# Convolution scans with linear attention: low parts in halves, affine and residual one pass later, outputs in one bank, and another order in the tail

## What was changed

- Low part: VectorE makes it in two halves at the end of the pass (chunk 3) and no longer in one piece at chunk 2; the high part on ScalarE moves from chunk 1 to chunk 2. TensorE waits for the half that it needs.
- The affine of the second norm (ScalarE) moves from the end of pass b into chunk 0 of pass b+1, and the residual (GpSimd) with it, ahead of `normalise_units`.
- Output chunks all go through `out_ps` (one of them was in `small_ps`); chunks 2 and 3 are issued after the queries and after the denominators of chunk 0.
- The statistics of the output are taken two chunks at a time; the small steps 4 and 5 move to new places in chunk 3.
- Tail: the sums go to another bank, the affine of image B-2 comes between two PSUM copies, the scale of the last image comes ahead of three of the four residual pieces, and its shift is computed on VectorE.

```diff
 def low_of(eng, b, par):
-    eng.tensor_tensor(split[:, par, 1], yn[:, par], split[:, par, 0], ALU.subtract).then_inc(low_part, 1)
+    for n in (slice(0, NW // 2), slice(NW // 2, NW)):
+        eng.tensor_tensor(split[:, par, 1, n], yn[:, par, n], split[:, par, 0, n],
+                          ALU.subtract).then_inc(low_part, 1)
...
 # GpSimd, iteration
+    if has_finished(b):
+        finish(b - 1, 1 - par)            # the residual, one pass later
     if prev:
         normalise_units(b, par, 0)
     if pp:
         scale_and_shift(b, par)
     if prev:
         normalise_units(b, par, 1)
-    if pp:
-        ... the residual of image b - 2
 # GpSimd, tail
     pool.wait_ge(tail_read, 6)
     scale_and_shift(B, 0)
-    for q in range(3):
+    residual(0)
+    pool.wait_ge(tail_read, 8)
+    scale_of_output(B + 1, 1)
+    for q in (1, 2, 3):
         residual(q)
-    pool.wait_ge(tail_read, 8)
-    scale_and_shift(B + 1, 1)
-    residual(3)
 # TensorE
 def output(c, cpar, i):
-    at_least(pe, proj_read, NCHUNK * c + (0, 0, 1, 3)[i])
+    at_least(pe, proj_read, NCHUNK * c + i)
 def iteration(b, par, cur, prev, pp):
     for i in range(4):
         if cur:
             token_major(b, par, i)
             keys(b, par, i)
-        if i == 0 and pp:
-            output(b - 2, par, 2)
         if i < 2 and prev:
             small(b, 2 * i)
         if cur and i == 3:
             gather(b, 2)
+        if i == 3 and pp:
+            small(b, 4)
         if cur:
             queries(b, par, i)
         if i == 0 and pp:
-            output(b - 2, par, 3)
+            output(b - 2, par, 2)
         ...
         if i < 2 and prev:
             denominators(b, par, i)
-        if i == 2 and pp:
-            small(b, 4)
-        if i == 3 and pp:
-            small(b, 5)
+        if i == 0 and pp:
+            output(b - 2, par, 3)
         if i == 3 and prev:
             output(b - 1, 1 - par, 0)
+        if i == 3 and pp:
+            small(b, 5)
         if cur and i == 3:
             gather(b, 3)
         if i == 3 and prev:
-            at_least(pe, small_read, small_step(b, 5 if pp else 3))
             output(b - 1, 1 - par, 1)
 # VectorE, iteration
-        if i == 1 and pp:
-            output_stats(b, par)
+        if i in (1, 2) and pp:
+            output_stats(b, par, i - 1)
...
-        if i == 2 and has_next(b, cur):
+        if i == 3 and has_next(b, cur):
             low_of(dve, b + 1, 1 - par)
 # ScalarE, iteration
         if i == 0 and pp:
-            collect(b - 2, par, (3,))
-        if i == 1 and has_next(b, cur):
+            collect(b - 2, par, (2, 3))
+        if i == 0 and has_finished(b):
+            affine(b - 1, 1 - par, slice(0, J))
+        if i == 2 and has_next(b, cur):
             high_of(b + 1, 1 - par)
     if prev:
         collect(b - 1, 1 - par, (0, 1))
-    if pp and not (isinstance(b, int) and b == B - 1):
-        affine(b, par, slice(0, J))
 # ScalarE, tail
     for i in range(NCHUNK):
         act.activation(proj[:, 1, chunk_of(i)], last_ps[i][:, :], ACT.Copy).then_inc(last_read, 1)
-    for rows in HALVES:
-        affine(B, 0, rows)
+        if i == 1:
+            for rows in HALVES:
+                affine(B, 0, rows)
```

More of the change, by code:

```diff
@@ L104, in build @@
         key_ps, tok_ps, acc_ps, query_ps, small_ps, out_ps = bank[0:2], bank[2], bank[3], bank[4:6], bank[6], bank[7]
-        proj_ps = (out_ps, small_ps, out_ps, out_ps)
         conv_rows = [[c[:, 0:GB * J].rearrange("p (b j) -> p b j", b=GB) for c in conv[g]] for g in range(GROUPS)]
@@ L211, in build @@
         last_stated = sem("last_stated")
-        last_out, last_read, last_sum, last_affine, last_ready = (sem("last_out"), sem("last_read"), sem("last_sum"),
-                                                                  sem("last_affine"), sem("last_ready"))
+        last_out, last_read, last_sum, last_affine = (sem("last_out"), sem("last_read"), sem("last_sum"),
+                                                      sem("last_affine"))
+        last_ready = [sem(f"last_ready{h}") for h in range(2)]
         proj_done, proj_read = sem("proj_done"), sem("proj_read")
@@ L257, in low_of, with has_finished @@
             at_least(eng, high_part, b + 1)
-            eng.tensor_tensor(split[:, par, 1], yn[:, par], split[:, par, 0], ALU.subtract).then_inc(low_part, 1)
+            for n in (slice(0, NW // 2), slice(NW // 2, NW)):
+                eng.tensor_tensor(split[:, par, 1, n], yn[:, par, n], split[:, par, 0, n],
+                                  ALU.subtract).then_inc(low_part, 1)
         def batches(eng, body):
-            for b in (0, 1):
-                body(b, b % 2, True, b >= 1, False)
+            for b in (0, 1, 2):
+                body(b, b % 2, True, b >= 1, b >= 2)
             with eng.Fori(0, (B - 4) // 2) as n:
                 for i in range(2):
-                    body(n * 2 + (2 + i), i, True, True, True)
-            for b in (B - 2, B - 1):
-                body(b, b % 2, True, True, True)
+                    body(n * 2 + (3 + i), 1 - i, True, True, True)
+            body(B - 1, 1, True, True, True)
+        def has_finished(b):
+            return not isinstance(b, int) or b > 2
         def one_head(m, h):
@@ L358, in _ @@
             for h, rows in enumerate(HALVES):
-                sp.wait_ge(last_ready, h + 1)
+                sp.wait_ge(last_ready[h], 1)
                 store(B - 1, rows, fin_tail[:, 1], (0,))
@@ L396, in normalise_units, with scale_of_output @@
                                             ALU.mult).then_inc(normed, 1)
-            def scale_and_shift(b, par):
+            def scale_of_output(b, par):
                 nc.gpsimd.tensor_tensor(scale2[:, par:par + 1], dev2[:, 1:2], half[:, 0:1], ALU.pow)\
@@ L404, in scale_and_shift @@
                                         ALU.mult).then_inc(scale_ready, 1)
+            def scale_and_shift(b, par):
+                scale_of_output(b, par)
                 at_least(pool, scale_ready, 2 * b)
@@ L408, in scale_and_shift, with finish @@
                                         norm[:, 3:4], ALU.mult, ALU.add).then_inc(affine_ready, 1)
+            def finish(b, par):
+                at_least(pool, affine_done, b - 1)
+                at_least(pool, stored, b * 32 - 63)
+                nc.gpsimd.tensor_tensor(
+                    fin[:, :, :].rearrange("p j w -> p w j"),
+                    proj[:, par, :].rearrange("p (w j) -> p w j", j=J),
+                    cols[:, :, bass.ds(b - 2, 1), :].rearrange("p w o j -> p w (o j)"), ALU.add)\
+                    .then_inc(fin_ready, 1)
             def iteration(b, par, cur, prev, pp):
+                if has_finished(b):
+                    finish(b - 1, 1 - par)
                 if prev:
@@ L419, in iteration @@
                     normalise_units(b, par, 1)
-                if pp:
[L422 to L428, removed]
             batches(pool, iteration)
+            finish(B - 1, 1)
             def residual(q):
@@ L497, in token_major @@
                     pe.wait_ge(first_low, i + 1)
-                elif first or i == 0:
-                    at_least(pe, low_part, b + 1)
+                elif first:
+                    pe.wait_ge(low_part, 1)
+                elif i % 2 == 0:
+                    at_least(pe, low_part, b * 2 + i // 2)
                 at_least(pe, tok_ready, 4 * b + i)
@@ L551, in gather, with sums @@
                 last.then_inc(acc_used, 1)
-            def sums():
+            def sums(to):
                 for d in range(2):
-                    nc.tensor.matmul(small_ps[:, 0:P], acc_s[:, d * P:(d + 1) * P], part[:, :],
+                    nc.tensor.matmul(to[:, 0:P], acc_s[:, d * P:(d + 1) * P], part[:, :],
                                      start=d == 0, stop=d == 1)
-                return nc.tensor.matmul(small_ps[:, P:2 * P], w_v[:, :], acc_g[:, :], start=True, stop=True)
+                return nc.tensor.matmul(to[:, P:2 * P], w_v[:, :], acc_g[:, :], start=True, stop=True)
             def group_sums(v):
@@ L567, in small @@
                 if n == 0:
-                    at_least(pe, proj_read, NCHUNK * (b - 2) + 2)
-                if n == 0:
                     at_least(pe, acc_read, b)
-                    last = sums()
+                    last = sums(small_ps)
                 if n == 2:
@@ L591, in output @@
             def output(c, cpar, i):
-                at_least(pe, proj_read, NCHUNK * c + (0, 0, 1, 3)[i])
+                at_least(pe, proj_read, NCHUNK * c + i)
                 at_least(pe, normed, UNITS * c + 2 * i + 2)
                 for d in range(2):
-                    last = nc.tensor.matmul(proj_ps[i][d * C:(d + 1) * C, :], mix[:, :],
+                    last = nc.tensor.matmul(out_ps[d * C:(d + 1) * C, :], mix[:, :],
                                             qp[:, cpar, 2 * i + d, :], start=True, stop=True)
@@ L675, in last_output @@
                 last.then_inc(last_out, 1)
```

(61 more changed lines are left out.)

## The program it belongs to

```python
def step(prev, cur):                       # four scans: down, up, right, left
    new = cur + relu(row_conv(prev, K))    # 9 taps, 64 -> 64 channels
    return new, new

xn  = group_norm(x, gn1_w, gn1_b)          # 32 groups
q, k, v = split(conv1x1(xn, w_qkv))        # 4 heads of 32
q, k = elu(q) + 1, elu(k) + 1
k_sum, kv = k.sum(tokens), einsum('bhnd,bhne->bhde', k, v)
o   = einsum('bhnd,bhde->bhne', q, kv) / (einsum('bhnd,bhd->bhn', q, k_sum) + 1e-6)
out = group_norm(conv1x1(o, w_out), gn2_w, gn2_b) + x
```

## Baseline

| | |
|---|---|
| time, median of 3 | 705.79 us (705.42 to 707.0) |
| profiled execution: its own time, its span | 706.54 us, 704.7 us |
| TensorE busy in the span | 636.4 us (90%) |
| VectorE | 570.4 us (81%) |
| ScalarE | 462.6 us (66%) |
| GpSimd | 140.8 us (20%) |
| DMA, packets and bytes | 63611, 43.27 MB |

### Its profile

How to read it: one execution, slowest core, us unless ns; L and a number is a source line. 1 busy time by engine, 2 the same in 40 slices (tenths; PEclk the granted TensorE clock), 3 DMA queues, 4 the chain that set the end, 5 groups by cost and what they waited for, 6 DMA issues and landing times.

```text
span 704.7 us, 27312 instructions
## 1 busy us (share of the span) xinstructions
PE 636.4 (90%) x10484; PEld 538.4 (76%) x10484; DVE 570.4 (81%) x1943; ACT 462.6 (66%) x1061; POOL 140.8 (20%) x115
## 2 busy tenths in 40 slices
PE   4999999999999899999999999698888898898960
PEld 4899999898888899999999999556454464554530
DVE  4899998888888798989999999897595686785682
ACT  3555666999999666666666666574666676676531
POOL 0023000000000000000000000000627658549363
PEclk9999999999999999999999999889999999999995
DMA  9999850000000000000000000002342835835756
GB/s 175 203 201 198 166 108 1 1 0 0 0 0 0 1 2 0 0 0 0 1 1 0 0 0 0 0 2 60 71 106 57 171 85 104 178 74 122 159 87 120
DMA packets 63611, 43.27 MB, mean 61 GB/s; under 512 B 42000, under 2 KB 56144, under 8 KB 63568
## 3 DMA queue, kind: packets, MB, share of 16 engines
q1 hardware_dynamic: 60272, 41.89, 30.1%
q10 hardware_dynamic: 3296, 0.82, 0.6%
HBM read 33.39 MB, written 9.31 MB: 61 GB/s over the span
## 4 chain that ended last, share of the span: by engine, by line
DVE 31%; PE 26%; issue 17%; POOL 12%; ACT 7%; DMA 3%; DVEq 1%; ACTq 1%; POOLq 0%; SPq 0%
PE bank L468 20%; DVE scan_rows L735 9%; POOL rows_h L395 9%; DVE parts L721 8%; DVE parts L735 7%; DVE fin L794 3%; ACT cols_w L1077 3%; POOL fin L424 2%; DMA rows_h<-bounce 2%; ACT parts L1061 2%; DVEq L735 1%; PE bank L597 1%; DMA yn<-L_conv_k_td 1%; PE bank L518 1%; PE bank L544 1%
## 5 line engine op out<-in xcount | busy, mean ns | idle before, releaser
L468 PE MATMUL bank<-parts 128*128 128x124 f16 (+2 forms) x7560 | 433.5, 219 | 16.1 <-DVE parts L236 8.7
L468 PEld LDWEIGHTS bank<-parts 128*128 128x128 f16 x7560 | 417.7, 98 | 31.8 <-issue 12.0
L1061 ACT ACTIVATE parts<-parts 128x128 f16<-128x128 f16 x508 | 157.1, 309 | 125.9 <-DVE parts L735 104.3
L721 DVE TENSOR_TENSOR parts<-scan_rows,parts 128x128 f16<-128x128 f32 x508 | 149.4, 294 | 14.2
L735 DVE SCALAR_TENSOR_TENSOR parts<-bank,cols_w 128x128 f16<-128x128 f32 x378 | 109.5, 290 | 19.9 <-PE bank L468 4.7
L735 DVE SCALAR_TENSOR_TENSOR scan_rows<-bank,cols_w 128x128 f32<-128x128 f32 x378 | 105.7, 280 | 0.1
L395 POOL TENSOR_TENSOR rows_h<-rows_h 128x512 f32<-128x512 f32 x56 | 81.9, 1495 | 73.4 <-DMA rows_h<-bounce 73.4
L384 POOL TENSOR_TENSOR scale<-dev,half 128x2 f32<-128x2 f32 (+1 forms) x2 | 2.1, 1038 | 412.0 <-DVE dev L819 412.0
L1077 ACT ACTIVATE cols_w<-scan_rows 64x256 f32 (+1 forms) x128 | 82.7, 646 | 2.3
L861 DVE SCALAR_TENSOR_TENSOR kp<-ex,bank 128x512 f32<-128x512 f32 x64 | 40.8, 679 | 43.4 <-ACT ex L1155 42.4
L1069 ACT ACTIVATE cols_w<-scan_rows 128x256 f32 x126 | 52.5, 417 | 5.7 <-DVE scan_rows L735 0.3
(11 more groups left out here) (133 smaller groups left out, 549.2 us busy)
## 6 DMA issues: line engine op xcount, KB each, us to landing
rows_h<-bounce SPq DMA_DIRECT2D x56, 256.0 KB, 5.0
cols_w<-x SPq DMA_DIRECT2D x12, 896.0 KB, 13.8
out<-fin SPq DMA_DIRECT2D x12, 512.0 KB, 7.7
cols_w<-x SPq DMA_DIRECT2D x6, 640.0 KB, 10.8
cols_w<-x SPq DMA_DIRECT2D x6, 256.0 KB, 7.2
out<-rows_h SPq DMA_DIRECT2D x6, 256.0 KB, 4.7
bounce<-recip SPq DMA_DIRECT2D x14, 64.0 KB, 3.3
out<-rows_h ACTq DMA_DIRECT2D x2, 256.0 KB, 6.5
```

The source lines that it names most:

```text
L468: last = nc.tensor.matmul(conv_rows[g][u % SLOTS][:, :, to], w[:, k, d, :], rows_16[:, u % SLOTS, g * GB:(g + 1) * GB, of], start=part_n = ...
L721: nc.vector.tensor_tensor(low[:, slot, gb, :], state[:, slot, gb, :], high[:, slot, gb, :], ALU.subtract).then_inc(low_ready[g], 1)
L1061: act.activation(high_down[:, slot, gb, :], high[:, slot, gb, :], ACT.Copy, scale=1.0 / LOW_SCALE).then_inc(down_ready[g], 1)
```

## A guess before measuring

The prediction took TensorE, busy 24.13 us of a 27.00 us pass, to set the pass. From 705.8 us it took 11 us for six passes and 3 us for the tail: 692 us, range 686 to 699 us.

## On the chip

New time over old: 0.9844, so faster.

| | before | after |
|---|---|---|
| time, median | 705.61 us | 695.63 us (694.95 to 696.73) |
| ratio, 95% interval | | 0.9844 (0.9829 to 0.9859) |
| span of the profiled execution | 704.7 us | 693.1 us |

The kernel is 1.6%, 10 us, faster. The two profiled spans differ by 11.6 us, since the execution profiled before took 706.54 us and the one profiled after 694.95 us, the shortest of its kernel. Here is the page of the kernel after: the span, the busy times, two lines of the 40 slices and two groups of GpSimd.

A forecast was written before the change was run, and what follows sets the result against it.

The forecast's parts named there:

- That TensorE sets the pass: Attention loop: TensorE, the fullest engine (24.13 of 27.00 us), sets the pass; only its 2.9 us idle can be won.
- 1.8 us back in each of six passes, 11 us: Attention loop: of TensorE's 2.9 us idle a pass, about half at the head, 1.8 us comes back; 11 us over six.
- The low part at the end, where VectorE had idle time: Attention loop: moved in halves from chunk 2, where it holds up VectorE, to VectorE's idle time; no size of its own.
- 3 us in the tail: Tail: one residual piece ahead of the scale, shift on VectorE; last affine about 4 us sooner, counted as 3 us.
- The way to the slower side: Pass head: GpSimd's residual ends after the reciprocals, TensorE stands about 2 us longer in five passes; 712 us, slower 0.05.

## Review

### Why the forecast time held, and where its reasons failed

The forecast was 692 us within 686 to 699; the kernel takes 695.6, 10 us less than before. The time came out within the range, but in part by luck: the two terms of the sum, 11 us in the passes and 3 in the tail, gave 7.5 and 1.2 us in the profiled executions, 2.9 us came from a stretch that was not in the sum, and the first step of the reasoning was wrong.

**The main cause of the gain.** In the kernel before, a pass lasts one round through GpSimd and DRAM, and the change takes work out of this round. In it TensorE makes the denominators of an image, their reciprocals go through DRAM, GpSimd multiplies the queries by them (8 units in two groups of 4), makes the scale and the shift of the output's norm in between, and TensorE needs the units for output chunk 2, behind which come the denominators of the next image. Read from the traces, from the start of one image's denominators to the next one's:

| leg of the round | before | after |
|---|---|---|
| denominators, reciprocals, DRAM, until GpSimd starts its units | 12.01 | 12.17 |
| units, until GpSimd starts the scale | 7.02 | 7.34 |
| scale and shift, until two more units | 1.57 | 2.86 |
| two units, until output 2 | 2.61 | 2.55 |
| output 2, until the denominators | 3.92 | 1.01 |
| sum | 27.13 | 25.93 |

Before, the sums, the queries and output 3 stood between output 2 and the denominators; now the denominators follow output 2 at once. That is 2.9 us off the round, and 1.7 us came back elsewhere in it, so that a pass gained 1.2 us. With outputs 2 and 3 alone put back in the changed kernel, it took as long as the one before (707.36 us, ratio 0.9987). Only part of that is the round itself: its passes at full clock were 0.4 to 0.6 us longer than the changed kernel's, and the others 2 to 4 us longer at a granted clock of 0.89 to 0.94.

The 7.34 us of the changed kernel hold 4.99 us of work and 2.35 us of waiting for the variance of the output. So its own passes are no longer set by the round through DRAM, but by a path that only then came up: TensorE's work from output 2 to the matmul of the variance (19.3 us, with waits of 0.38 and 0.80 us in it), then variance, scale, shift and two units (6.7 us). This is read from the timeline; no run with more work on TensorE was made in the changed kernel to test it.

With the affine alone put back at the end of the pass the changed kernel took 702.45 us (ratio 0.9936). TensorE then stood 2.34 us for the gathered sums. At full clock its passes 2 to 5 were 2.7, 1.3, 0.6 and 0.6 us longer than the changed kernel's, and pass 7 was 2.1 us shorter. So taking the affine out of the head was a part of the gain too, though in the later passes far less than the affine's 2.1 us.

**That TensorE sets the pass** was the step that failed. It had been argued from the busy shares: 24.13 us of 27.00. With 0.9 us of extra matmuls in each pass of the kernel before, five passes became only 1.0 us longer where 4.5 us had been added. (The whole kernel became 3.5 us longer, 1.8 of it in the tail, where the granted clock had fallen.) The engine with the largest busy share was still waiting, and GpSimd, the least busy of the four with 17.6 us a pass, was on the path, since the DRAM way stands between its two stretches of work. The chain of waits of the kernel before follows this round through one whole pass; in the passes before that GpSimd stands 8.8 to 9.5 us for the reciprocals.

**1.8 us back in each of six passes, 11 us.** Passes 2 to 7 gave 7.5 us: 3.1 in pass 2, 1.2 in each of the next four, and 0.5 lost in pass 7. The forecast took the idle time at the head for the loss and saw no new waits. There are three: GpSimd waits 2.35 us for the variance, which had been ready in time; its scale and shift take 2.9 us instead of 1.6 beside VectorE's low part; and the affine in chunk 0 delays chunk 1's exponentials, for which TensorE pays 0.80 us. With VectorE taking the variance ahead of the queries, the time stayed the same within the intervals (ratio 0.9833 for 0.9844): the wait was still 2.03 us, and GpSimd's shift then took 2.26 us instead of 0.34.

**The low part at the end, where VectorE had idle time.** The low part is VectorE's subtraction that makes the low half of the split image. The idle time was VectorE's, but the low part costs GpSimd 1.3 to 2.0 us wherever it meets it: four units took 7.02 us beside it in the kernel before and 4.99 us without it. The move carried this cost to scale and shift (2.86 us instead of 1.57). Moved alone in the kernel before, it made the kernel slower (711.84 us, ratio 1.0062); put back in the changed kernel it made that slower than before (717.85 us, ratio 1.0118), with TensorE's clock down to half behind 2.9 us of idle time. The parts of the change cannot be priced one by one: put back one at a time, outputs, affine and low part cost 10, 6.5 and 19 us (by their ratios against 0.9844), 35 us and not 10 together, and the one that was tried alone lost.

**A gain that was not forecast: 2.9 us before the passes that finish images.** In pass 1 of the kernel before, ScalarE reached the high part before its input existed and stood 4.21 us; TensorE stood for the tokens and the keys behind it and its granted clock was 0.79 between 495 and 500 us. In the changed kernel the high part comes one chunk later and the input is there. Half of the 2.9 us lies there; the other half came earlier, in pass 0, where TensorE had stood 1.64 us for keys that VectorE made behind the low part. In their place is a new wait of 2.53 us, for the first low half at the head of pass 1, and the gain of pass 1 hangs on what the clock does behind it. The profiled kernels with the outputs or the affine put back have the same work in this stretch and the same wait. Their granted clock fell to 0.66 in the 5 us behind it, and their pass 1 took 26.9 and 27.4 us, where the changed kernel, at a full clock, took 25.95 and the one before 27.4. So the 1.5 us of pass 1 are not a gain that is sure to come.

**3 us in the tail.** It was 1.2. The last scale did come 3.1 us sooner, and the last affine 4.9 us sooner, counted from the variance of the image before. But three residual pieces then ran beside VectorE's two last sums: on GpSimd three pieces took 6.79 us instead of 3.68, on VectorE the sums took 2.67 and 2.91 us instead of 1.95 and 1.89. And the stores, now closer together, ended 9.0 us behind the last of this work and not 7.8.

**The way to the slower side** was that the residual, now in front of the units on GpSimd, would end after the reciprocals had landed. It did not come: the residual ended 2.1 us before them.

### What to carry to other kernels

A busy share of 90% does not say that an engine sets the loop: follow the chain of waits once around, from an instruction to the same one an iteration later, and compare its length with the loop's. If the round goes through a lightly busy engine and a DRAM way, it is shortened by issuing the start of the next round (here the denominators) as soon as its last input is used. Then look for the path that comes up next: here 2.9 us went out of the round and a pass gained 1.2, as the variance was now late. When VectorE work with two SBUF inputs is moved, look at what GpSimd does at the new place.

### What the runs showed of the hardware

VectorE's subtraction, with two operands in SBUF, holds GpSimd up. Beside its two halves of 1.17 us, one-column instructions of GpSimd that take 0.3 to 0.6 us alone took 1.47, 2.19 and 2.26 us. The Trainium skill, page "SBUF — State Buffer", section "Who interferes with whom", states that a VectorE instruction with two SBUF inputs contends with a GpSimd instruction that reads SBUF, that the port pair they share is an exclusive lock, and that the order of issue decides who blocks. These traces agree. The first of the three started 0.16 us behind a half of 1.17 us, so that 1.01 us of it were left; with the instruction's own 0.56 that makes 1.57 us, where 1.47 were measured. The other two started 0.24 and 0.23 us behind the first half and ended 0.08 and 0.14 us after the second, so that they got no turn between the halves. The cost goes both ways: with the low part put back in chunk 2, beside GpSimd's units, the two halves took 4.05 us instead of 2.35.

TensorE's clock punished small delays more than the delays themselves were worth. In the changed kernel with the low part put back, the engine was busy for 1.34 of 3 us and 1.78 of the next 3, and the granted clock then stood at 0.50, the lower of its two levels, for the following 3 us; the pass with that wait of 2.9 us was 4.9 us longer than the changed kernel's. In the 3 us after that, behind 3 us of unbroken work, it was back at 0.78. The Trainium skill, page "TensorE: Matmul & The Clock Gate", section "What's actually happening", says that the gate is throttled by default and that activity releases it; the fall behind idle time and the return behind it agree. The same wait did not always bring it down: behind the one of 2.5 us at the head of pass 1, the granted clock of the next 5 us stayed at 1.00 in the profiled executions of the changed kernel and of the one with the variance ahead of the queries, and was 0.66, 0.66 and 0.73 in those with the outputs put back, with the affine put back, and with the low part alone moved. Executions of one kernel spread with it: with the outputs put back they lay between 701.48 and 710.57 us, with mean clocks of 0.976 and 0.959.
